# A graph layer on 100,000 nodes: outputs stored per block, two steps sooner, instead of per pair

### What is the reference?

```python
h = jnp.maximum(_layernorm(x, axis=-1), 0.0)       # x: 100000 x 128, float32
msg = jax.nn.relu(h[src] + edge_attr)              # 25000 edges, dst sorted
agg = jax.ops.segment_sum(msg, dst, num_segments=100000)
g = (1.0 + eps) * h + agg
g = jax.nn.relu(g @ W1 + b1)                       # W1, W2: 128 x 128
out = x + (g @ W2 + b2)
```

### Which lines change?

Each block is stored by itself, at lag 14 (a store on every step), when its own addition is done. Node loads stay by pairs at lag 16. The semaphores of the slots count two stores per pair.

```diff
-STORE_LAG = 16
-ROUNDS = (N_BLOCKS - (U - STORE_LAG)) // U
+STORE_LAG = 14
+LOAD_LAG = 16
+ROUNDS = (N_BLOCKS - (U - LOAD_LAG)) // U
...
-                at_least(dve, stored[s // 2], 16 * (i * (UP // O_SLOTS) + c // 2 // O_SLOTS))
+                at_least(dve, stored[s // 2], 32 * (i * (UP // O_SLOTS) + c // 2 // O_SLOTS))
...
             def store(i, c):
-                k = c // 2 % O_SLOTS
-                act.wait_ge(o_ready, no(i, c) + 2)
-                if isinstance(i, int) and no(i, c) == LAST - 1:
-                    act.dma_start(out[(LAST - 1) * BLOCK:LAST * BLOCK, :].rearrange("(p j) f -> p (j f)", j=TILES),
-                                  o_t[:, 2 * k, :, :].rearrange("p j f -> p (j f)")).then_inc(stored[k], 16)
+                k, b = c // 2 % O_SLOTS, c % 2
+                act.wait_ge(o_ready, no(i, c) + 1)
+                if is_last(i, c):
                     act.dma_start(out[LAST * BLOCK:NODES, :].rearrange("(p j) f -> p (j f)", j=TILES),
-                                  o_t[LAST_P0:128, 2 * k + 1, :, :].rearrange("p j f -> p (j f)")).then_inc(stored[k], 16)
+                                  o_t[LAST_P0:128, 2 * k + b, :, :].rearrange("p j f -> p (j f)")).then_inc(stored[k], 16)
                 else:
-                    act.dma_start(out[bass.ds(no(i, c) * BLOCK, 2 * BLOCK), :].rearrange("(b p j) f -> p b (j f)", b=2, j=TILES),
-                                  o_t[:, 2 * k:2 * k + 2, :, :].rearrange("p b j f -> p b (j f)")).then_inc(stored[k], 16)
+                    act.dma_start(out[bass.ds(no(i, c) * BLOCK, BLOCK), :].rearrange("(p j) f -> p (j f)", j=TILES),
+                                  o_t[:, 2 * k + b, :, :].rearrange("p j f -> p (j f)")).then_inc(stored[k], 16)
...
-                if (c - STORE_LAG) % 2 == 0:
-                    run_product(store, i, c, STORE_LAG)
-
-                    if not (isinstance(i, int) and i * U + c < STORE_LAG):
-                        run(lambda i, c: load_x(act, i, c), i, c, STORE_LAG - U)
+                run_product(store, i, c, STORE_LAG)
+                if c % 2 == 0 and not (isinstance(i, int) and i * U + c < LOAD_LAG):
+                    run(lambda i, c: load_x(act, i, c), i, c, LOAD_LAG - U)
...
-                    act.wait_ge(stored[k], 16 * (uses + (k == (N_PAIRS - 1) % O_SLOTS)))
+                    act.wait_ge(stored[k], 32 * uses)
```

### What does the profiler show before the change?

The page is one execution under the profiler, slowest core; times in us unless marked ns, Lnnn a source line. Parts: engine busy times, 40 slices in busy tenths (PEclk is TensorE's granted clock), DMA queues, the critical chain, the costliest instruction groups (busy, mean ns, idle before and its releaser), DMA issues.

```text
span 609.5 us, 15492 instructions
## 1 busy us (share of the span) xinstructions
PE 565.8 (93%) x3631; PEld 455.4 (75%) x3631; DVE 563.2 (92%) x1530; ACT 565.2 (93%) x1332; POOL 302.8 (50%) x464
## 2 busy tenths in 40 slices
PE   1069889999999999999999999999999999999997
PEld 0048657788788788788788788788788788788785
DVE  6597999999999999999999999999999999999874
ACT  1559899999999999999999999999999999999993
POOL 7785855535546536536456536536546536411000
PEclk9999999999999999999999999999999999999999
DMA  6578979889899899899899899899889899885424
GB/s 200 174 234 237 324 236 303 282 279 302 287 289 299 284 277 307 278 286 311 266 289 300 286 280 304 282 283 314 274 279 312 275 302 308 258 257 200 133 105 151
DMA packets 123884, 162.21 MB, mean 266 GB/s; under 512 B 19987, under 2 KB 58128, under 8 KB 123852
## 3 DMA queue, kind: packets, MB, share of 16 engines
q10 hardware_dynamic: 53122, 99.67, 47.8%
q1 hardware_dynamic: 64458, 49.32, 27.0%
q0 software_dynamic: 6272, 12.86, 8.3%
HBM read 97.39 MB, written 64.40 MB: 265 GB/s over the span
## 4 chain that ended last, share of the span: by engine, by line
PE 83%; DMA 5%; ACT 4%; POOL 2%; issue 2%; SPq 1%; ACTq 1%; DVE 1%; POOLq 0%
PE ps_o L1138 26%; PE ps_u L1126 26%; PE ps_h L1119 15%; PE ps_h L1111 13%; PE ps_o L1134 3%; ACT h_t L983 2%; DMA xs_t<-in_x,ind_t 2%; DMA msgs<-z_t 2%; POOL xs_t L526 1%; SPq L415 1%; ACT hT L996 1%; ACT uT L1001 1%; DMA ind_t<-in_indices 1%; POOL z_t L543 1%; SPq L418 0%
## 5 line engine op out<-in xcount | busy, mean ns | idle before, releaser
L983 ACT ACTIVATE h_t<-x_t,nbias,rstd 128x128 f32<-128x128 f32 x784 | 339.6, 578 | 2.1 <-DVE nbias L638 1.3
L1138 PEld LDWEIGHTS ps_o<-w_sb,uT 128*128 128x128 f32 x1568 | 205.1, 191 | 80.5 <-issue 69.6
L526 POOL DMA_INDIRECT xs_t<-in_x,ind_t x196 | 195.2, 996 | 48.1 <-issue 46.7
L1126 PE MATMUL ps_u<-hT,w_sb 128*128 128x512 f32 x392 | 207.1, 610 | 9.1 <-ACT hT L996 9.1
L1138 PE MATMUL ps_o<-w_sb,uT 128*128 128x128 f32 x1568 | 206.2, 275 | 0.0
L543 POOL TENSOR_SCALAR z_t<-xs_t,rstd,nbias 128x128 f32<-128x128 f32 x184 | 90.4, 498 | 197.3 <-DVE nbias L777 194.5
L832 DVE TENSOR_TENSOR o_t<-ps_o,x_t 128x512 f32<-128x512 f32 x196 | 132.9, 678 | 25.5 <-PE ps_o L1138 23.8
L1001 ACT ACTIVATE uT<-ps_u,b_sb 128x512 f32<-128x512 f32 x196 | 150.5, 768 | 2.0 <-PE ps_u L1126 2.0
L628 DVE BATCH_NORM_STATS2 stats<-x_t 128x6 f32<-128x256 f32 x392 | 147.3, 417 | 0.0
L996 ACT ACTIVATE hT<-ps_h 128x512 f32<-128x512 f32 x196 | 133.0, 678 | 6.4 <-PE ps_h L1119 4.6
L1111 PE MATMUL ps_h<-ident,h_t 128*128 128x128 f32 x784 | 118.6, 274 | 16.1 <-issue 16.1
(11 more groups left out here) (82 smaller groups left out, 190.1 us busy)
## 6 DMA issues: line engine op xcount, KB each, us to landing
out<-o_t ACTq DMA_DIRECT2D x97, 512.0 KB, 3.7
x_t<-in_x ACTq DMA_DIRECT2D x91, 512.0 KB, 6.4
v_t<-msgs SPq DMA_DIRECT2D x294, 66.0 KB
msgs<-z_t SPq DMA_DIRECT2D x48, 264.0 KB
ea_t<-in_edge_attr SPq DMA_DIRECT2D x48, 256.0 KB, 5.8
xs_t<-in_x,ind_t POOLq DMA_INDIRECT x196
x_t<-in_x SPq DMA_DIRECT2D x6, 512.0 KB, 4.0
ind_t<-in_indices SPq DMA_DIRECT2D x43, 4.0 KB, 5.2
```

Source lines behind the costliest of these rows:

```text
L526: pool.indirect_dma_start(out=xs_t[:, slot, j, :], out_offset=None, in_=x, in_offset=bass.IndirectOffsetOnAxis(ap=ind_t[:, slot, 0, j:j + ...
L983: last = sc.activation(h_t[:, c % H_SLOTS, j, :], x_t[:, c, j, :], ACT.Relu, bias=nbias[:, k, o + j:o + j + 1], scale=rstd[:, k, o + j:o + ...
L1126: te.matmul(ps_u[c % 2][:], w1_sb[:], hT[:, c % 4, :], start=True, stop=True).then_inc(psu_ready, 1)
L1138: last = te.matmul(ps[:, 128 * j:128 * j + 128], uT[:, c % 4, 128 * j:128 * j + 128], w2_sb[:], start=(j == 0 and not b2_by_pe(i, c)), sto ...
```

### How fast was the old version?

| | |
|---|---|
| median of 3 runs | 612.63 us (608.15 to 612.64) |
| the profiled execution | 611.18 us, span 609.5 us |
| TensorE busy (modelled ends) | 565.8 us, 93% |
| ScalarE busy | 565.2 us, 93% |
| VectorE busy | 563.2 us, 92% |
| GpSimd busy | 302.8 us, 50% |
| granted TensorE clock | 1.0 |
| DMA moved | 162.21 MB, mean 266 GB/s |
| stores of a pair | 97 of 512.0 KB, 3.7 us from issue to landing |
| loads of a pair from ScalarE's queue | 91 of 512.0 KB, 6.4 us |

### Faster or slower?

| | before | after |
|---|---|---|
| median | 610.44 us (6 runs, 608.15 to 612.64) | 622.16 us (6 runs, 618.22 to 624.49) |
| the profiled execution's span | 609.5 us | 622.1 us |
| ScalarE busy | 565.2 us | 566.9 us |
| TensorE busy (modelled ends) | 565.8 us | 569.6 us |
| VectorE busy | 563.2 us | 563.2 us |

A forecast was written before the change was run, and what follows sets the result against it. The prediction took ScalarE to set the pace in the steady stage. From 612.63 us before, it added 1 us for gaps and took off 0.6 us at the end: about 613.0 us, range 608.5 to 618.5 us.

The forecast's parts named there:

- So the change costs something only where it leaves ScalarE without work, or where it ends later: Steady stage: ScalarE, busy 100.00 of 100 us, sets the pace, so only its lost work or a later finish adds time.
- the 98 added issues: ScalarE's queue: about 98 more 256 KB store issues, 0.39 us each as measured before, mostly hidden because the queue runs ahead.
- the wait for a later addition on even steps: Even steps: store waits for the addition ending at 310.08; store and load end near 311.2, about 0.2 us before the copy.
- gaps behind late additions: Steady stage: where an addition is later ScalarE gets a gap, but VectorE catches up; about 1 us in sum, an estimate.
- The end: Last two stores: the last can be issued at 606.25, 0.4 us sooner, with less queued ahead; 0.6 us gained in all.
- The other end that it named: Every even step: extra issue and later wait starve ScalarE, 98 times about 0.1 us, giving 622 us; slower by over 1%: 0.17.

### Why was the prediction wrong?

It gave 613.0 us, in a range of 608.5 to 618.5 us, and the kernel took 622.16 us. The 613.0 us stood on a median before of 612.63 us from three runs; six runs gave 610.44 us. So 0.4 us more was forecast, and 11.7 us more was measured.

**The main cause, which the sum had no term for.** The body of ScalarE's loop of 24 steps grew from 353 to 388 instructions and no longer stayed in the engine's instruction memory; code was fetched again by DMA every time the loop went round. In the steady stage, from 160 to 500 us, there were no instruction packets before and 22 of 8 KB after. ScalarE, which had been busy 100 of 100 us, stood still for about 2 us at each of five turns, the places where the loop goes back to its first step, 10.0 us in all. The profile calls these waits "issue": it shows nothing that held them. With the changed stores kept and the loop cut to 343 instructions the kernel took 610.66 us, 0.9988 of the kernel before (0.9969 to 1.0007). With the old stores kept and the loop padded to 390 instructions it took 627.85 us. With the old kernel's loop unchanged and only moved by 64 instructions it took 623.99 us, where the old kernel took 611.48 us beside these runs.

**The step that failed: "So the change costs something only where it leaves ScalarE without work, or where it ends later".** The sentence is true, but the step built on it failed: the prediction looked for such places only in one step of the loop, and never at its turn. It counted the 98 added issues as time on a queue and put them at nothing as instructions in a body that repeats. Those 35 instructions of the body cost 10.0 us of stops, and some 4.4 us behind them.

**Right: the issues themselves are hidden.** An issue of a store, 0.39 us before and 0.34 us after, ran beside ScalarE's activations. Between the turns no time was lost: the start of block 108's copy was 7.65 us late, as that of block 102 was.

**Wrong, without effect: the wait for a later addition on even steps.** The prediction matched the store with an addition one block too late, at 309.42 us in the trace before where the right one began at 306.08 us, and so saw only 0.2 us of room. For gaps behind late additions it put 1 us into the sum; none was measured. Counted through in the trace after, the store of block 86 was issued at 311.50 us and its addition had begun at 307.96 us; over blocks 40 to 179 no store was issued less than 1.1 us after the start of its addition, which takes 0.68 us. With two stores in place of one, issued no sooner than before, three of four runs took 625.44 to 631.04 us, so the loss did not need the later wait.

**The end, roughly right.** The prediction let it gain 0.6 us. From the start of the last addition to the end of the span it took 2.95 us in place of 3.97 us, so 1.0 us less. With the same stores and the shorter loop it took 3.34 us, 0.6 us less. These are single traces, and which size holds is open.

**The other end that it named.** It named 622 us, by starving ScalarE 0.1 us at every even step. That came close to the measured number by luck, for the traces exclude the mechanism: the loss lies in five turns.

**The parts of the loss.** From the copy of block 36 to that of block 150 the kernel after lost 13.69 + 1.63 = 15.3 us. From copy to copy a turn took 5.28 to 5.58 us where it had taken 3.21 us, 10.9 us over the five. The remaining 4.4 us came in the steps behind three of the turns, where TensorE's granted clock stood at 0.57 to 0.63 in a stretch of 3 us; the two turns without it cost 2.0 and 2.2 us, no more than the stop. That the clock made these 4.4 us is argued from this match alone. The start before block 36 was 1.6 us ahead in this one trace, and 1.1 us ahead with the shorter loop; its reason was not looked for. 15.3 - 1.6 - 1.0 gives 12.7 us, where the two spans differ by 12.6 us.

### What carries over to other kernels?

A loop on an engine that has no idle time has to be looked at as code too: before adding an instruction per step to it, count its body in the compiled program and look whether the profile has instruction packets in the steady stage; even if it has none, the kernel may stand just below the edge, and code added ahead of the loop can push it over as well. When "issue" idle appears at even distances, divide the distance by the time of a step. If that gives the number of steps in the loop, first take out waits that other waits cover, and judge the change by that kernel.

### What did the runs show of the hardware?

- An unchanged loop of 353 instructions ran without a stop at one place and with a stop of 1.5 to 2.8 us at every turn when moved by 64 instructions: 611.48 against 623.99 us. Bodies of 388, 389 and 390 instructions stopped at their places, one of 343 did not.
- I estimate that the loop before reaches into three pieces of code of 8 KB and the ones that stopped into four. Inside a loop of the kernel after, packets began at 177.48, 200.96 and 224.58 us, some 23.6 us apart, and the loop of 388 instructions took 72.1 us, which gives about 128 instructions in a piece. So 388 instructions reach into four pieces wherever they begin, and 353 into three or four. The exact edge was not measured. Four pieces, three of the loop and one fetched ahead, would be the 32 KiB that the Trainium skill, "Runtime: NRT & Kernel Launch", "Instruction fetch mechanics", states for most engines; no run here shows that size by itself.
- A stop of ScalarE of 2 us became one of TensorE, which in 155 to 158 us worked for 1.64 of 3.00 us. Behind three of five such turns its granted clock then fell, to 0.63 in 158 to 161 us, which is the lower of its levels, 1.2 in place of 2.4 GHz, for the greater part of that stretch, and about 1.5 us more were lost. In the three microseconds up to the end of the stop TensorE had worked for 1.64, 1.67 and 1.55 us where the clock then fell, and for 1.69 and 1.42 us where it did not. With the loop moved by 64 instructions it fell behind one of five turns, to 0.56 in 233 to 236 us. What decides was not tried.
